# A graph layer and an expert layer on one core: where the zero fill of the token slots is issued, the order of TensorE in a step, and the node update's activation

## The chip, the core and the metric

The kernel runs on one core of a Trainium2 chip. The core has five engines that run side by side and wait for each other by semaphores: TensorE (PE; its weight loads are shown as PEld), VectorE (DVE), ScalarE (ACT), GpSimd (POOL) and SyncE (SP). SyncE, ScalarE and GpSimd can issue DMA transfers, each into a queue of its own; all queues are served by the same 16 DMA engines. The metric is device time in microseconds (us) of one execution, the median of several runs.

## The reference

The input is 3,125 nodes of 256 numbers and 53,125 edges. Two layers follow each other:

```python
_x = x @ W_down + b_down                                   # x is the normed input, 64 columns
l0_pair = _x[j] * rbf_r * factor_r                         # one row for each edge
agg0 = segment_sum(l0_pair, i); agg1, aggh = the same times 5 and times 3 factors
l0_node = _x * agg0 @ W_up0 + b_up0
l1_node = sum(square(_x * agg1 @ W_up1)); lh_node = sum(square(_x * aggh @ W_uph))
h = silu(layernorm(concat(l0_node, l1_node, lh_node) @ W_n1 + b_n1))
x = x + (h @ W_n2 + b_n2 + normed input)
H = gelu(layernorm(x) @ W1 + b1)                           # 1024 columns
probs = softmax(H @ Wg + bg); e = argmax(probs)            # 8 experts
x = x + probs[e] * (H @ Wd[e] + bd[e])
```

The silu, u times the logistic function of u, is the activation that the change touches.

## The kernel before

**Edges (start to about 624 us).** Edges are worked in 26 chunks of 16 tiles of 128. For each chunk TensorE counts the rank of each edge within its bucket of nodes (`ranks`, `carry`, L842), spreads distances (L815) and gathers the source rows (L865); VectorE builds one-hots and row numbers (`places`, `rows_of`) and multiplies the fields (L1314, L1318); GpSimd scatters the chunk's 16 tiles into the array `sorted_edges` in memory, one indirect DMA for a tile (L511). The buffers of a chunk are two, so chunk c can be filled only after the scatter of chunk c-2 has landed. From chunk 12 on (`LATE`) the sums of the parts that are already sorted run beside it: SyncE loads a slot tile (`load_slots`, L385, a ring of four), VectorE makes its one-hot (`slot_hot`, L1334 and L1338), TensorE sums it (`slot_sums`, L885). How many sums follow each chunk is fixed by the table `DUE_AT`: six after each of the chunks 12 to 17, seven after 18 and 19, four or five later. In the same loop ScalarE issues, after its work for chunk 13 and for chunk 16, two DMAs that write zeros into `sorted_tokens` (`msrt`, L688), the array into which GpSimd scatters the tokens by expert much later (L538).

**The fused stage (about 628 to 949 us).** The 25 node tiles go through one pipeline that is written out by `stages`: step n runs each function for tile n minus its lag, in a fixed order on each engine. On TensorE a full step holds `sums(0)` and `sums(1)` (L946, the last part of the edges of tile n, in two halves through one bank), `up` (L968, tile n-2), `n1` (L977, n-3), `gate` (L1031, n-7), `lift(0)` and `lift(1)` (L1004, n-6), `turn_h` and `turn_x` (L780, n-4 and n-5), `n2` (L997, n-4) and `logits` (L1038, n-7). SyncE loads the node tile's edges into a ring of three (`load_last`, L433): the load for tile t goes out when `sums(1)` of tile t-3 is done, and VectorE needs it in `hot` of tile t, in step t-1. `n1` waits for the first two of ScalarE's `squares` (L695, L696), which follow `up` at once; `n2` waits for ScalarE's copy `turned_h` (L709), which follows `turn_h` at once. VectorE's step is `pairx` (L1478), `hot` (L1460, L1464), `add_last(0)` (L1471), the two row norms (L1497 to L1525, with GpSimd's power L524 and L526 between, then L1534 to L1540), `add_last(1)` and `norms` (L1485). ScalarE's step is `squares`, `gathered`, `turned_h`, `gelu(0)`, `silu` (L705), `gelu(1)` and `turned_x`. Where Silu and Gelu follow each other, the program holds an ACT_TABLE_LOAD between them.

**Routing and experts (949 us to the end).** VectorE places the tokens, GpSimd scatters them (L538), and 29 slots of 128 tokens go through the expert.

Of the kernel before, what the change touches and what calls it, by code (L numbers as in the profile page):

```python
# [7 lines left out]
ALU = mybir.AluOpType  # L8
ACT = mybir.ActivationFunctionType
# [38 lines left out]
PIECES = 4  # L48
LATE = 12
# [29 lines left out]
def gnn_moe(nc, x, src, dst, dst_row, dst_at, edge_rows, w_down, b_down, w_up0, b_up0, w_up1, w_uph,  # L79
            w_n1, b_n1, ln_g, ln_b, w_n2, b_n2, w1, b1, wg, bg, wd, bd, out):  # L80
    ctx = ExitStack()
    with ctx:
# [24 lines left out]
        def take_work(n):  # L107
# [166 lines left out]
            nx_ready up_ps left_sb up_sb red_sb n1_ps n1_read ln_m ln_e ln_r ln_v hid_v sil_in sil_out th_ps th_sb y_ps y_read  # L274
# [73 lines left out]
        def _(sp):  # L348
# [90 lines left out]

            def fused():  # L440
                for t in range(NT):
                    load_last(t)
                    if t == RING:
                        load_w1()

            def general():
                def spill_rows(h, t):
                    if not (isinstance(h, int) and h == 0 and t == 0):
                        sp.wait_ge(s["sp_v"], 2 * (h * STEP + t))
                    sp.dma_start(sp_row, edge_rows.rearrange("(h p t) c -> p h t c", p=L, t=STEP)[:, bass.ds(h, 1), t, :]  # L450
                                 .rearrange("p h c -> p (h c)")).then_inc(s["sp_ld"], 16)

                load_w1()
                for t in range(STEP):
                    spill_rows(0, t)
                with sp.Fori(1, NSUB) as h:
                    for t in range(STEP):
                        spill_rows(h, t)
# [27 lines left out]
        def _(gp):  # L486
# [48 lines left out]
            gp.wait_ge(s["zfill_m"], 32)  # L535
# [28 lines left out]
        def _(act):  # L564
# [114 lines left out]
            for c in range(LATE, CHUNKS):  # L679
                fields(c)  # L680
                if c + 1 < CHUNKS:
                    picks(2 * c + 2)
                    picks(2 * c + 3)
                for n in due(c):
                    copy_sums(n)
                if c in (13, 16):
                    n0 = (MSLOTS + 1) * (c - 13) // 3
                    act.dma_start(msrt.rearrange("(p a) r -> p (a r)", p=L).rearrange("p (n c) -> p n c", c=MREC // 2)[:, n0:n0 + MSLOTS + 1, :],  # L688
                                  zeros[:, 0:MREC // 2].unsqueeze(1).broadcast_to([L, MSLOTS + 1, MREC // 2])).then_inc(s["zfill_m"], 16)
# [11 lines left out]

            def silu(t, par):
                act.wait_ge(s["sil_in"], t + 1)
                act.wait_ge(s["th_ps"], t + 1)
                act.activation(hs[par], u[par], ACT.Silu).then_inc(s["sil_out"], 1)  # L705

            def turned_h(t, par):
                act.wait_ge(s["th_ps"], t + 1 + 2)
                act.activation(ht[par], ps[5][:, 0:D].rearrange("p (k n) -> p k n", k=2), ACT.Copy).then_inc(s["th_sb"], 1)  # L709
# [63 lines left out]
        def _(pe):  # L773
# [266 lines left out]
            def fused():  # L1040
                stages((((0, sums(0), 0), (2, up, 0)),
                        ((3, n1, 0), (7, gate, 0), (6, lift(0), 0), (4, turn_h, 0)),
                        ((4, n2, 0), (7, logits, 0)),
                        ((0, sums(1), 0), (6, lift(1), 0), (5, turn_x, 0))))
# [79 lines left out]
        def _(dve):  # L1124
# [432 lines left out]

            def take_g(t, par):
# [3 lines left out]
            def fused():  # L1562
                stages((((1, pairx, 0),), ((-1, hot, 0),), ((0, add_last(0), 0), (3, norm_in, 5)),
                        ((3, norm_out, 2), (0, add_last(1), 0), (2, norms, 0))))
# [39 lines left out]
            def general():  # L1604
# [5 lines left out]
                def tile(t, par):  # L1610
                    pairx(t, par, general=True)
                    norms(t, par)
                    for n_, h, f in ((2 * t, (t, par), None), (2 * t + 1, None, (t, par))):
                        rows_in(n_, h, f)
                        rows_out(n_, h, f)
# [167 lines left out]
```

## Time and profile before

| what | value |
|---|---|
| median of 3 runs | 1231.85 us (1226.98 to 1234.87) |
| profiled execution, its own time | 1228.04 us |
| its span | 1226.0 us |
| mean granted TensorE clock | 0.773 |
| PE busy | 849.4 us |
| DVE busy | 711.9 us |
| POOL busy | 494.5 us |
| ACT busy | 420.8 us |

The span is what the profiler saw from the first to the last instruction; the profiled execution's own time is 2.04 us longer. Busy shares are means over stages of different kinds, so what an edit is worth has to be read from the stage in which it lies. In a timeline row the number in brackets is how long the engine stood idle before the row, and the name behind the arrow what ended the wait.

### The profile page before, as it was taken

The page shows a single profiled execution, that of the slowest core. Times are in us where ns is not written, and L with a number is a line of the kernel's source. Part 1 is how long each engine was busy: PE and PEld are TensorE (multiplying, and loading weights), DVE is VectorE, ACT ScalarE, POOL GpSimd, SP SyncE. Part 2 cuts the span into 40 slices and gives each one's busy share as a digit, 9 for nine tenths or more (in the row PEclk, how much of TensorE's full clock was granted, in tenths as well). Part 3 has the DMA queues.
Part 4 walks back from the last instruction along what each step waited for, and adds up shares of the span by engine and source line. Part 5 has one row for each costly group of instructions (what it writes and reads, how often), then busy time and mean ns, then how long its engine had stood idle before and what let it go on. Part 6 is the DMA issues. An engine that isn't in the chain of part 4 may idle for free.

```text
span 1226.0 us, 21780 instructions
## 1 busy us (share of the span) xinstructions
PE 849.4 (69%) x7430; PEld 700.4 (57%) x7431; DVE 711.9 (58%) x1827; ACT 420.8 (34%) x981; POOL 494.5 (40%) x538
## 2 busy tenths in 40 slices
PE   2565742436747478766647899999987039999996
PEld 2454432325536366555525677777776039999895
DVE  6878687576758577888756776776652201111111
ACT  2232421212312222313002566666665014444331
POOL 0567777777757746577720111011010521111111
PEclk9855765555757655666656999999999569999999
DMA  9787485674865944443231110110071331112110
GB/s 259 203 205 201 105 211 143 138 188 119 176 168 142 221 111 113 123 119 102 80 95 30 31 31 21 31 31 22 11 254 55 129 121 52 46 51 57 49 50 18
DMA packets 113307, 132.23 MB, mean 108 GB/s; under 512 B 44799, under 2 KB 84309, under 8 KB 113079
## 3 DMA queue, kind: packets, MB, share of 16 engines
q1 hardware_dynamic: 73799, 88.54, 27.6%
q0 software_dynamic: 16704, 25.54, 6.7%
q10 hardware_dynamic: 22704, 16.86, 6.2%
q8 instruction: 58, 0.95, 0.3%
q14 instruction: 42, 0.34, 0.1%
HBM read 68.13 MB, written 63.40 MB: 107 GB/s over the span
## 4 chain that ended last, share of the span: by engine, by line
PE 56%; DVE 17%; issue 11%; DMA 6%; POOL 5%; ACT 5%; ACTq 0%; POOLq 0%; SPq 0%; DVEq 0%
PE bank L1004 16%; PE bank L885 10%; PE bank L1103 8%; POOL sorted_edges L511 5%; DMA recs<-sorted_edges 3%; PE bank L977 3%; PE bank L968 3%; DVE arena L1278 3%; PE bank L946 3%; PE bank L842 2%; PE bank L865 2%; DVE work L1289 2%; PE bank L997 2%; DVE work L1294 1%; PE bank L780 1%
## 5 line engine op out<-in xcount | busy, mean ns | idle before, releaser
L511 POOL DMA_INDIRECT sorted_edges<-work x416 | 410.3, 986 | 208.8 <-issue 172.5
L1004 PE MATMUL bank<-work,w_sb 128*128 128x128 f32 x1728 | 212.4, 279 | 4.9 <-ACT work L752 2.9
L1004 PEld LDWEIGHTS bank<-work,w_sb 128*128 128x128 f32 x1728 | 202.7, 193 | 15.8 <-issue 10.9
L885 PE MATMUL bank<-recs,w_sb 80*64 80x144 f32 (+2 forms) x912 | 112.8, 423 | 71.5 <-DVE arena L1348 27.0
L721 ACT ACTIVATE arena<-bank,b1c 128x128 f32<-128x128 f32 x432 | 119.9, 377 | 122.1 <-PE bank L1004 121.8
L885 PEld LDWEIGHTS bank<-recs,w_sb 80*64 80x64 f32 (+2 forms) x912 | 93.2, 208 | 87.5 <-issue 87.5
L524 POOL TENSOR_SCALAR v<-mv 128x2 f32<-128x2 f32 x27 | 10.4, 387 | 277.9 <-DVE mv L1519 235.3
L1721 DVE TENSOR_TENSOR work<-bank,arena 128x256 f32<-128x256 f32 x29 | 12.3, 425 | 170.4 <-PE bank L1103 170.4
L543 POOL DMA_INDIRECT out_x<-work,oix x29 | 28.5, 984 | 197.7 <-DVE work L1723 183.1
L1103 PE MATMUL bank<-arena 128*128 x464 | 104.8, 379 | 0.0
L602 ACT ACTIVATE arena<-bank,from_p 128x1024 bf16<-128x1024 f32 x52 | 57.7, 1110 | 135.4 <-PE bank L815 118.5
L1278 DVE TENSOR_SCALAR arena<-keys,arena 128x101 bf16<-128x101 bf16 x416 | 99.3, 339 | 0.1
L1103 PEld LDWEIGHTS bank<-arena 128*128 128x128 f32 x464 | 86.0, 190 | 10.5
L815 PE MATMUL bank<-arena,identb 52*128 52x512 bf16 x104 | 45.0, 527 | 65.9 <-ACT arena L602 65.9
L842 PE MATMUL bank<-arena,uppb 128*128 128x101 bf16 x416 | 42.1, 273 | 67.5 <-DVE work L1289 67.5
L1338 DVE TENSOR_TENSOR recs<-bank,w_sb 80x1152 f32<-80x1152 f32 (+2 forms) x57 | 77.3, 1356 | 11.8 <-PE bank L885 10.2
L842 PEld LDWEIGHTS bank<-arena,uppb 128*128 128x128 bf16 x416 | 31.5, 131 | 78.7 <-DVE work L1289 73.9
L865 PEld LDWEIGHTS bank<-arena 128*128 128x128 bf16 x1248 | 60.3, 123 | 22.6 <-issue 18.4
L865 PE MATMUL bank<-arena 128*128 128x64 bf16 x1248 | 64.3, 229 | 3.6 <-DMA arena<-pair_table_parts 3.6
L1289 DVE TENSOR_TENSOR work<-bank,arena 128x808 f32<-128x808 f32 x52 | 51.6, 992 | 21.8 <-PE bank L842 21.0
L630 ACT ACTIVATE arena<-bank 128x288 f32<-128x288 f32 x50 | 17.8, 408 | 124.8 <-PE bank L885 124.8
L606 ACT ACTIVATE arena<-arena 128x1024 bf16<-128x1024 bf16 x52 | 54.9, 1057 | 1.7
(209 smaller groups left out, 1333.7 us busy)
## 6 DMA issues: line engine op xcount, KB each, us to landing
arena<-in_edge_rows SPq DMA_DIRECT2D x26, 584.0 KB, 5.0
sorted_edges<-work SPq DMA_DIRECT2D x8, 1850.0 KB
sorted_tokens<-work ACTq DMA_DIRECT2D x2, 4240.5 KB, 32.2
arena<-in_L_ffn_Wd SPq DMA_DIRECT2D x8, 1024.0 KB, 12.6
arena<-sorted_tokens SPq DMA_DIRECT2D x29, 257.0 KB, 2.7
arena<-sorted_edges SPq DMA_DIRECT2D x25, 296.0 KB, 2.8
sorted_edges<-work POOLq DMA_INDIRECT x416
w_sb<-sorted_edges SPq DMA_DIRECT2D x19, 296.0 KB
```

The source lines that it names most:

```text
L511: gp.indirect_dma_start(out=srt[:, :], out_offset=bass.IndirectOffsetOnAxis(ap=posi[:, c * CHUNK + t:c * CHUNK + t + 1], axis=0), in_=rec[ ...
L602: act.activation(away[n % 2], halves[:, :, :].rearrange("p b e -> p (b e)"), ACT.Abs, bias=from_p[:, :]).then_inc(s["abs_v"], 1)
L606: act.activation(pick[n].rearrange("p t e -> p (t e)"), away[n % 2], ACT.Relu, bias=1.0, scale=-1.0).then_inc(s["pick_v"], 1)
L721: done = act.activation(out_[:, lo + m, :], ps[bank][:, m * L:(m + 1) * L], ACT.Gelu, bias=b1c[:, lo + m:lo + m + 1])
L842: done = nc.tensor.matmul(rank, m[:, :], onehot[:, par * CHUNK + k * STEP + t, 0:NK], start=False, stop=True, skip_group_check=True)
L865: done = nc.tensor.matmul(ps[5 + n % 2][:, t * P:(t + 1) * P], pick[n][:, t, :], xwin[n][:, j, :], start=(j == 0), stop=(j == 2))
L885: done = nc.tensor.matmul(ps[3 + q // 2][h * P:(h + 1) * P, q % 2 * BW:(q % 2 + 1) * BW], sl_ring[n % SL_RING][0:CAPS[part], b, 0:P], sl_o ...
L1004: done = nc.tensor.matmul(out_[:, m * L:(m + 1) * L], w1_sb[:, k, (lo + m) * L:(lo + m + 1) * L], a[:, k, :], start=(k == 0), stop=(k == 1))
L1103: done = nc.tensor.matmul(ps[6 + par][:, 0:D], hh2[par][:, m, :], wd_sb[:, bass.ds(ex * (HID // L * D) + m * D, D)], start=(m == 0), stop= ...
L1278: done = dve.tensor_scalar(onehot[:, c % 2 * CHUNK + t, 0:NK], keys[:, :], pairf[:, col:col + 1], val[:, col:col + 1], ALU.is_equal, ALU.mult)
L1289: dve.tensor_tensor(prod[:, cols, 0:NK], ps[0][:, 0:NK].unsqueeze(1).broadcast_to([L, STEP, NK]), own_, ALU.mult).then_inc(s["rank_read"], 1)
L1338: dve.tensor_tensor(*nine).then_inc(s["sl_ohs"], 1)
```

## The change

Three edits, in one diff. First, the zero fill of `sorted_tokens` leaves ScalarE's queue and its chunks 13 and 16; it is cut into eight pieces and issued by SyncE in the fused stage, one piece behind each of the ring loads of tiles 5 to 12. Second, TensorE's step has another order: `gate` stands ahead of `n1`, and `sums(1)` stands between `turn_h` and `n2`. Third, silu(u) is made as half of u times (1 + tanh(u/2)): ScalarE's `silu` becomes a Tanh with scale 0.5, VectorE gets a new instruction `swish` (tanh plus one, times u) in the next step behind `pairx`, and the factor one half is put into ScalarE's copy `turned_h`.

```diff
+PIECES_M = 8
 ...
+            def clear_tokens(piece):
+                n0, n1 = (2 * (MSLOTS + 1) * n // PIECES_M for n in (piece, piece + 1))
+                sp.dma_start(msrt.rearrange("(p a) r -> p (a r)", p=L).rearrange("p (n c) -> p n c", c=MREC // 2)[:, n0:n1, :],
+                             zeros[:, 0:MREC // 2].unsqueeze(1).broadcast_to([L, n1 - n0, MREC // 2])).then_inc(s["zfill_m"], 16)
+
             def fused():
                 for t in range(NT):
                     load_last(t)
                     if t == RING:
                         load_w1()
+                    if 0 <= t - RING - 2 < PIECES_M:
+                        clear_tokens(t - RING - 2)
 ...
-            gp.wait_ge(s["zfill_m"], 32)
+            gp.wait_ge(s["zfill_m"], 16 * PIECES_M)
 ...
-                if c in (13, 16):
-                    n0 = (MSLOTS + 1) * (c - 13) // 3
-                    act.dma_start(msrt.rearrange("(p a) r -> p (a r)", p=L).rearrange("p (n c) -> p n c", c=MREC // 2)[:, n0:n0 + MSLOTS + 1, :],
-                                  zeros[:, 0:MREC // 2].unsqueeze(1).broadcast_to([L, MSLOTS + 1, MREC // 2])).then_inc(s["zfill_m"], 16)
 ...
-                act.activation(hs[par], u[par], ACT.Silu).then_inc(s["sil_out"], 1)
+                act.activation(hs[par], u[par], ACT.Tanh, scale=0.5).then_inc(s["tanh_out"], 1)
 ...
-                act.activation(ht[par], ps[5][:, 0:D].rearrange("p (k n) -> p k n", k=2), ACT.Copy).then_inc(s["th_sb"], 1)
+                act.activation(ht[par], ps[5][:, 0:D].rearrange("p (k n) -> p k n", k=2), ACT.Copy, scale=0.5).then_inc(s["th_sb"], 1)
 ...
-                        ((3, n1, 0), (7, gate, 0), (6, lift(0), 0), (4, turn_h, 0)),
-                        ((4, n2, 0), (7, logits, 0)),
-                        ((0, sums(1), 0), (6, lift(1), 0), (5, turn_x, 0))))
+                        ((7, gate, 0), (3, n1, 0), (6, lift(0), 0), (4, turn_h, 0)),
+                        ((0, sums(1), 0), (4, n2, 0), (7, logits, 0)),
+                        ((6, lift(1), 0), (5, turn_x, 0))))
 ...
+            def swish(t, par):
+                dve.wait_ge(s["tanh_out"], t + 1)
+                dve.scalar_tensor_tensor(hs[par], hs[par], 1.0, u[par], ALU.add, ALU.mult).then_inc(s["sil_out"], 1)
+
 ...
-                stages((((1, pairx, 0),), ((-1, hot, 0),), ((0, add_last(0), 0), (3, norm_in, 5)),
+                stages((((1, pairx, 0), (4, swish, 0)), ((-1, hot, 0),), ((0, add_last(0), 0), (3, norm_in, 5)),
```

TensorE, part of one full step of the fused stage, before (the names of L968, L977 and the others stand above):

```order
L968 MATMUL bank<-arena,wup 128x256 x2
L977 MATMUL bank<-wn,work 128x256 x3
L1031 MATMUL bank<-arena,wgs 32x128 x8
L1004 MATMUL bank<-work,w_sb 128x128 x8
L780 MATMUL bank<-ident,work 128x128 x2
L997 MATMUL bank<-wn,work 128x256 x2
L1038 MATMUL bank<-fours,g 128x8
L946 MATMUL bank<-arena 64x144 x4
```

The same part with the change; line numbers are 7 higher (L975 is `up`, L984 `n1`, L1038 now `gate`, L1011 `lift`, L787 the turns, L953 `sums`, L1004 now `n2`, L1045 `logits`):

```order
L975 MATMUL bank<-arena,wup 128x256 x2
L1038 MATMUL bank<-arena,wgs 32x128 x8
L984 MATMUL bank<-wn,work 128x256 x3
L1011 MATMUL bank<-work,w_sb 128x128 x8
L787 MATMUL bank<-ident,work 128x128 x2
L953 MATMUL bank<-arena 64x144 x4
L1004 MATMUL bank<-wn,work 128x256 x2
L1045 MATMUL bank<-fours,g 128x8
```

The eight instructions of `gate` have moved ahead of `n1`, and the four of `sums(1)` ahead of `n2`; nothing is added or removed.

SyncE, the start of the fused stage, before (L433 is a ring load, L438 the load of W1, L464 and L466 the experts' loads):

```order
L433 DMA arena<-sorted_edges 128x592 x4
L438 DMA w_sb<-in_L_ffn_W 128x2x1024
L433 DMA arena<-sorted_edges 128x592 x21
L329 UNCONDITIONAL_BRANCH
L464 DMA arena<-in_L_ffn_bd 128x2048
```

With the change (L434 is the ring load, L443 a piece of the fill):

```order
L434 DMA arena<-sorted_edges 128x592 x4
L439 DMA w_sb<-in_L_ffn_W 128x2x1024
L434 DMA arena<-sorted_edges 128x592 x2
L443 DMA sorted_tokens<-work 128x8x257
L434 DMA arena<-sorted_edges 128x592
L443 DMA sorted_tokens<-work 128x8x257
```

A piece stands between each ring load and the next one, eight times, in the queue that carries the loads.

VectorE at the turn from one full step to the next, before (L1485 is `norms`, L1478 `pairx`, L1460 and L1464 `hot`):

```order
L1471 TENSOR_TENSOR arena<-arena,bank 128x288
L1485 TENSOR_REDUCE work<-arena 128x128 x2
L1478 TENSOR_TENSOR arena<-arena,xT 128x4x9x16
L1460 TENSOR_TENSOR arena<-arena,iota_w 128x128
L1464 TENSOR_TENSOR arena<-arena 128x1152
```

With the change:

```order
L1478 TENSOR_TENSOR arena<-arena,bank 128x288
L1492 TENSOR_REDUCE work<-arena 128x128 x2
L1485 TENSOR_TENSOR arena<-arena,xT 128x4x9x16
L1567 SCALAR_TENSOR_TENSOR work<-work 128x256
L1467 TENSOR_TENSOR arena<-arena,iota_w 128x128
L1471 TENSOR_TENSOR arena<-arena 128x1152
```

The one row more is `swish`. On ScalarE the two L688 DMAs are gone, and of the ACT_TABLE_LOADs of the fused stage one is left, ahead of the first Gelu.

## Rows read from the trace of the kernel before

**Rows 1.** Busy time by stretch: us, PE, PEld, DVE, ACT, POOL, PEclk, DMA share, GB/s.
```profile
322.50:354.70 32.20, 13.33 (x158) 10.56 (x157) 16.24 (x32) 6.18 (x12) 19.54 (x20) 0.66 0.99 210
...
366.30:386.70 20.40, 14.54 (x180) 11.26 (x181) 18.81 (x40) 6.73 (x13) 15.52 (x17) 0.83 0.52 133
```

**Rows 2.** The DMA issues of the page: count, KB each, us to landing.
```profile
sorted_tokens<-work ACTq DMA_DIRECT2D x2, 4240.5 KB, 32.2
...
arena<-sorted_edges SPq DMA_DIRECT2D x25, 296.0 KB, 2.8
```

**Rows 3.** The chain of waits: start us, us, what it waited through.
```profile
329.51 18.57 DMA recs<-sorted_edges
...
412.77 17.77 DMA recs<-sorted_edges
```

**Rows 4.** Timeline of PE, first count of chunks 13 to 18 (start, us, work).
```profile
299.79 0.86 PE L842 MATMUL bank<-arena,uppb 128*128 128x101 bf16 x8
...
321.99 0.68 PE L842 MATMUL bank<-arena,uppb 128*128 128x101 bf16 x8
...
357.13 0.86 PE L842 MATMUL bank<-arena,uppb 128*128 128x101 bf16 x8
...
376.94 0.55 PE L842 MATMUL bank<-arena,uppb 128*128 128x101 bf16 x8
...
400.49 0.69 PE L842 MATMUL bank<-arena,uppb 128*128 128x101 bf16 x8
...
434.59 0.86 PE L842 MATMUL bank<-arena,uppb 128*128 128x101 bf16 x8
```

**Rows 5.** Timeline of POOL: first scatters of chunk 14 and of chunk 18.
```profile
335.39 0.98 POOL L511 DMA_INDIRECT sorted_edges<-work  x1 [0.30 <-issue]
...
443.28 0.98 POOL L511 DMA_INDIRECT sorted_edges<-work  x1 [14.74 <-DVE work L1318]
```

**Rows 6.** Timeline of PE over one full step of the fused stage.
```profile
780.81 0.71 PE L946 MATMUL bank<-arena 128*64 128x144 f32 x8
...
783.45 1.53 PE L977 MATMUL bank<-wn,work 128*128 128x256 f32 x6 [0.53 <-ACT arena L696]
784.92 0.65 PE L1031 MATMUL bank<-arena,wgs 128*32 128x128 f32 x16
785.49 2.05 PE L1004 MATMUL bank<-work,w_sb 128*128 128x128 f32 x16
...
788.23 1.13 PE L997 MATMUL bank<-wn,work 128*128 128x256 f32 x4 [0.47 <-ACT work L709]
...
789.41 0.71 PE L946 MATMUL bank<-arena 128*64 128x144 f32 x8
...
792.26 0.71 PE L946 MATMUL bank<-arena 128*64 128x144 f32 x8
```

**Rows 7.** Timeline of DVE: two steps without PE waits, then a full one.
```profile
670.11 0.75 DVE L1478 TENSOR_TENSOR arena<-arena,xT 128x576 f32<-128x576 f32 x1
...
679.42 0.74 DVE L1478 TENSOR_TENSOR arena<-arena,xT 128x576 f32<-128x576 f32 x1
...
788.43 0.48 DVE L1534 SCALAR_TENSOR_TENSOR work<-work,r,bet 128x256 f32<-128x256 f32 x1 [1.00 <-POOL r L526]
```

**Rows 8.** Groups of ScalarE by line: count, busy us, mean ns, idle before.
```profile
L705 ACT ACT_TABLE_LOAD x23 | 29.5, 1283 | 0.4
```

**Rows 9.** Timeline of PE, first full gate and last steps, idle in brackets.
```profile
691.87 1.53 PE L977 MATMUL bank<-wn,work 128*128 128x256 f32 x6 [1.21 <-ACT arena L696]
...
907.88 1.53 PE L977 MATMUL bank<-wn,work 128*128 128x256 f32 x6 [1.04 <-ACT arena L696]
...
918.20 0.65 PE L1031 MATMUL bank<-arena,wgs 128*32 128x128 f32 x16 [0.77 <-ACT arena L721]
...
927.05 0.65 PE L1031 MATMUL bank<-arena,wgs 128*32 128x128 f32 x16 [2.17 <-ACT arena L721]
...
935.05 0.64 PE L1031 MATMUL bank<-arena,wgs 128*32 128x128 f32 x16 [1.33 <-ACT arena L721]
```

More of the change, by code:

```diff
@@ L273, in gnn_moe @@
             sl_oh sl_ohs sl_ps sl_cp sl_add x_b oh_w ohs_ready agg_ps agg_sb
-            nx_ready up_ps left_sb up_sb red_sb n1_ps n1_read ln_m ln_e ln_r ln_v hid_v sil_in sil_out th_ps th_sb y_ps y_read
+            nx_ready up_ps left_sb up_sb red_sb n1_ps n1_read ln_m ln_e ln_r ln_v hid_v sil_in tanh_out sil_out th_ps th_sb y_ps y_read
             xf_ready tx_ps tx_sb h_ps h_sb g4_ps g4_sb g_ps g_read
@@ L453, in general @@
                 load_w1()
+                for piece in range(PIECES_M):
+                    clear_tokens(piece)
                 for t in range(STEP):
@@ L1612, in tile @@
                     norms(t, par)
-                    for n_, h, f in ((2 * t, (t, par), None), (2 * t + 1, None, (t, par))):
-                        rows_in(n_, h, f)
-                        rows_out(n_, h, f)
+                    rows_in(2 * t, (t, par), None)
+                    rows_out(2 * t, (t, par), None)
+                    swish(t, par)
+                    rows_in(2 * t + 1, None, (t, par))
+                    rows_out(2 * t + 1, None, (t, par))
                     take_g(t, par)
```

## The prediction

> **What bounds the kernel now.** I read the stretches first, then the DMA issues, the chain of waits, and the timelines of TensorE, GpSimd and VectorE where the chain runs. Two places matter to this change.
>
> The first is the edge stage between 322 and 435 us. ScalarE issues each half of the zero fill as one transfer of 4240.5 KB that takes 32.2 us to land [rows 2]. In the stretch of the first half the DMA engines are busy at 0.99 of their time; in a like stretch without a fill at 0.52 [rows 1]. The chain of waits passes in just these two stretches through the landing of a slot tile, once for 18.57 and once for 17.77 us [rows 3]; the ring loads of about the same kind (296 KB) land in 2.8 us elsewhere [rows 2]. So here the bound is a load that stands in a crowd of fill packets: the slot's one-hot waits for it, the slot sum for the one-hot, and the next chunk's counts are behind that sum on TensorE.
>
> The second is the fused stage. A full step lasts 792.26 − 780.81 = 11.45 us [rows 6]. TensorE is idle in it twice: 0.53 us ahead of `n1`, waiting for ScalarE's squares, and 0.47 us ahead of `n2`, waiting for ScalarE's copy; everything else in the step follows without a gap. So TensorE's own work, 11.45 − 0.53 − 0.47 = 10.45 us, is the floor, and two ScalarE latencies stand on top of it.
>
> **The fill, taken out of the edge stage.** From one chunk's first count to the next I read 22.19 us for chunk 13, 35.14 for 14, 19.81 for 15, 23.55 for 16 and 34.10 for 17 [rows 4]; all five carry six slot sums. The three without a fill have a mean of 21.85. If chunks 14 and 17 come down to that, 13.29 + 12.25 = 25.5 us go. With each of the two at the slowest clean chunk (23.55) it is 22.1, at the fastest (19.81) 29.6.
>
> What is late next there is GpSimd. Its scatters follow each other at 0.98 + 0.30 us [rows 5], so 16 of them take 16 × 1.29 = 20.6 us for a chunk. Chunk 14's first scatter stands at 335.39; without any gap chunk 18's could come at 335.39 + 4 × 20.6 = 417.8 instead of 443.28 [rows 5], that is 25.5 us earlier. The scatter therefore permits the sum at this point, but hardly more; ahead of chunk 18 it waits 14.74 us for VectorE, so it is not the bound today. I take 25.5, and keep 22 and 29.6 as the ends. ScalarE's two issue instructions cost nothing; it waits for TensorE in those chunks anyway.
>
> **The fill, put into the fused stage.** A piece is an eighth of the whole, 2 × 4240.5 / 8 = 1060 KB, at the slow rate of the crowded stretch 32.2 / 4 = 8.0 us. SyncE issues it behind the ring load of tile t and a step ahead of the next ring load. With the new order `sums(1)` of tile t−3 ends some 7 us into its step; the load that it releases is needed at `hot` of tile t, about 1.4 us into step t−1: 3.4 + 10.45 + 1.4 = 15 us later, against 2.8 us for landing. So even with a whole piece ahead of it (8.0 + 2.8 = 10.8) a load is in time. I cost this at nothing; the cover is the ring of three, and it is gone when a piece takes about 10 us or more in every step. GpSimd's wait for the fill is met two hundred us before it is reached.
>
> **TensorE's order.** `gate` now fills the wait ahead of `n1`: it occupies TensorE for 785.49 − 784.92 = 0.57 us [rows 6], against 0.53 to cover. Its own input, `gelu(1)` of the step before, is ready: that Gelu follows `lift(1)`, and `sums(0)` and `up` lie between. `sums(1)`, some 0.65 to 0.71 us [rows 6], fills the 0.47 us ahead of `n2`. It needs `add_last(0)`, which VectorE has finished before `n1` ends. So a full step should take 10.45 us. Full steps are those that contain every function: n = 8 to 24, 17 of them, 17 × 1.00 = 17.0 us.
>
> **Tanh and swish.** ScalarE's Tanh replaces a Silu of the same size and none of its 46 table loads in this stage remain but one (23 ahead of Silu [rows 8], as many again ahead of Gelu by the order, 1283 ns each); in a full step they lie in time in which ScalarE would wait for TensorE, so this is worth nothing there. VectorE gets one instruction more, priced by L1534, an operation of the same kind and size: 0.48 us [rows 7]. Where VectorE ran without waiting for TensorE a step took 679.42 − 670.11 = 9.31 us [rows 7], GpSimd's power included; with `swish` 9.79, still 0.66 under 10.45. `turn_h` needs the swish about 6 us into the step, and it is done after about 1.5. No cost in full steps.
>
> **The two ends of the stage.** In the first step with a gate the squares are late by table loads, and TensorE waits 1.21 us [rows 9]; with the 0.47 of that step and of the step before this gives 2.1 back, while in two filling steps, which VectorE bounds, `swish` takes 2 × 0.48: +1.2. At the end, 0.53 goes in the step n = 25, 1.04 in n = 26, and the 2.17 ahead of a gate falls to the 1.33 seen without table loads, 0.84; a gate that had `n1` in front of it waited 0.77 and now has not, so it waits 1.33, −0.56 [rows 9]. Together +1.8.
>
> **Sum.** 25.5 + 17.0 + 1.2 + 1.8 = 45.5 us from the profiled execution's 1228.04 gives 1182.5. That execution lies 3.8 us below the median of the runs shown, so from the median it would be 1186.4. I predict 1184.
>
> **Rivals.**
> *The scatter takes part of it back.* For: its pace, 20.6 us a chunk, is nearly that of a clean chunk, and chunk c's buffers wait for the scatter of c−2. Against: the 14.74 us idle ahead of chunk 18. If half of the 25.5 is lost, the time is 1197. Chance 0.16.
>
> *VectorE becomes the bound of the full step.* For: `add_last(1)`, `norms`, `pairx` and `swish` now follow each other without a gap. Against: the 9.31 us step. If the step comes to 11.0, 17 × 0.55 us of the gain are missing, and the time is 1193. Chance 0.12.
>
> *The stalls of chunks 14 and 17 are not the fill's* and stay: 17.0 + 1.2 + 1.8 = 20 us remain, 1210. Against: the DMA share and both landings. Chance 0.04.
>
> *Slower: SyncE's queue becomes the bound of the fused stage.* The ring load of tile t+1 stands behind a piece in the same queue. A step then lasts at least as long as a piece and a load. With 10.45 us steps nothing is lost up to some 10 us a piece; for the kernel to lose 1% (12 us) on top of the 45.5 gained, eight steps must be longer by 7.2 us each, so a piece must take over 17 us. For: in the crowded stretch slot loads took 18 us, so a small load can be held up by fill packets. Against: 32.2 us for four times a piece's bytes, with other traffic beside it; the fused stage has little of that. Time if so: above 1244. Chance 0.03. The Trainium skill's page "DMA: Bandwidth & Descriptors" (section on queues, rings and completion order) bears on this rival: each DMA engine takes packets in turn from the queues that have work, but works through one queue in ring order. By that rule the fill in ScalarE's queue only shared the engines with the slot loads, and in SyncE's queue a load has to wait for the whole piece ahead of it. The trace shows the sharing (0.99 busy [rows 1]) and no case of the second, which the sum above allows for.
>
> My forecast has 0.62, with a range of its own from 1174 (late gain 29.6, fused 22, from the fastest run) to 1195 (22 and 15, from the median). The last 0.03 is for a gain beyond that.
>
> **Range and chances.** From 1173 to 1201 takes in my case and the two of part gains. One per cent, about what can be told from no change in this kernel, is 12.3 us. All but the slower rival, and a rest of 0.03 for gains that vanish elsewhere, are faster by more: 0.94 faster, 0.03 within, 0.03 slower.
>
> **What would show it.** Right: first counts of chunks 14 and 17 some 20 to 24 us ahead of the next chunk's; no landing of over 10 us in the chain there; chunk 18's first scatter near 418; full steps of 10.4 to 10.5 us with no idle ahead of `n1` and `n2`; one table load in the fused stage; ring loads still landing long before `hot`. Wrong: GpSimd without any gap from chunk 14 on and the edge stage's end less than 20 us earlier; a wait of TensorE for VectorE in each full step; `hot` waiting for a ring load in steps 4 to 12.

## The result, and the profile after

The change takes 1171.99 us (median of 4 runs, 1171.51 to 1175.37) where the kernel before, run beside it, takes 1230.57 (4 runs): a ratio of 0.953, with an interval of [0.949, 0.957]. I had predicted 1184 with a range that ended at 1173, so the change gained more than I allowed for, by 1 us at the range's end. The profiled execution of the change took 1175.37 us against the 1182.5 to which the sum led; that execution was the longest of its four, while the one of before, with 1228.04, lay 2.5 us below the median of the runs. Between the two profiles 52.7 us went; my sum had 45.5.

The table cuts the span into stages, by the starts of groups in TensorE's timeline. "Edges" runs to the first `sums(0)`, "filling" from there to `up` of step 8, "step" is a sixteenth of the time from there to `up` of step 24, "end" runs from there to the last `logits`, and the last column is routing and experts together. All in us.

| run | edges | filling | step | end | rest |
|---|---|---|---|---|---|
| before | 630.57 | 70.74 | 11.45 | 63.67 | 277.85 |
| change | 603.72 | 71.21 | 10.04 | 59.81 | 278.18 |
| difference | −26.85 | +0.47 | −1.405 (x16: −22.49) | −3.86 | +0.33 |

**The edge stage.** The busy time of the same two stretches as in [rows 1] (us, PE, PEld, DVE, ACT, POOL, clock, DMA share, GB/s):

```profile
322.50:354.70 32.20, 24.51 (x271) 20.49 (x270) 27.18 (x56) 10.99 (x17) 23.44 (x24) 0.66 0.47 127
366.30:386.70 20.40, 16.83 (x168) 13.98 (x166) 16.87 (x35) 6.57 (x12) 15.81 (x16) 0.58 0.51 133
```

The DMA share of 0.99 has become 0.47, and VectorE's busy time in the first stretch has gone from 16.24 to 27.18. The longest landing of a slot tile on the chain between 290 and 450 us is now this one (start, us, what), in place of the 18.57 and 17.77 of [rows 3]:

```profile
398.84 4.81 DMA recs<-sorted_edges
```

TensorE's timeline, first counts of chunks 14, 15, 17 and 18, as in [rows 4] (start, us, work; where a row has fewer than x8, the view's window ended in it, and only the start is read):

```profile
318.22 0.55 PE L849 MATMUL bank<-arena,uppb 128*128 128x101 bf16 x8
...
341.65 0.61 PE L849 MATMUL bank<-arena,uppb 128*128 128x101 bf16 x5
...
385.79 0.43 PE L849 MATMUL bank<-arena,uppb 128*128 128x101 bf16 x3
...
406.82 0.36 PE L849 MATMUL bank<-arena,uppb 128*128 128x101 bf16 x4
```

Chunk 14 takes 23.43 us instead of 35.14, chunk 17 21.03 instead of 34.10. From the first count of chunk 13 (297.36) to that of chunk 18 it is 109.46 us, against 134.80 before: 25.3 less. GpSimd's timeline, the first scatters of chunks 14, 18 and 19, as in [rows 5]:

```profile
335.20 0.98 POOL L521 DMA_INDIRECT sorted_edges<-work  x1 [0.30 <-issue]
...
419.25 0.98 POOL L521 DMA_INDIRECT sorted_edges<-work  x1 [0.30 <-issue]
...
442.00 0.98 POOL L521 DMA_INDIRECT sorted_edges<-work  x1 [2.46 <-DVE work L1325]
```

64 scatters lie between the first two rows, 1.31 us each: GpSimd goes from chunk 14 to the end of chunk 18 with one pause of 1.77 us, so it has next to no room left there. That it now sets the pace is not shown: the chain of waits between 290 and 450 us names GpSimd nowhere, and in the last row GpSimd itself waits 2.46 us for VectorE.

**The fused stage.** The DMA issues of the page, as in [rows 2] (count, KB each, median us to landing; six of the eight pieces have this size, two are a little larger):

```profile
arena<-sorted_edges SPq DMA_DIRECT2D x25, 296.0 KB, 2.9
...
sorted_tokens<-work SPq DMA_DIRECT2D x6, 1028.0 KB, 7.3
```

TensorE over one full step, as in [rows 6]:

```profile
684.34 0.71 PE L953 MATMUL bank<-arena 128*64 128x144 f32 x8
684.98 1.47 PE L975 MATMUL bank<-arena,wup 64*128 64x64 f32 x16
686.38 0.64 PE L1038 MATMUL bank<-arena,wgs 128*32 128x128 f32 x16
686.98 1.53 PE L984 MATMUL bank<-wn,work 128*128 128x256 f32 x6
688.35 1.95 PE L1011 MATMUL bank<-work,w_sb 128*128 128x128 f32 x16
690.14 0.38 PE L787 MATMUL bank<-ident,work 128*128 128x128 f32 x2
690.45 0.71 PE L953 MATMUL bank<-arena 128*64 128x144 f32 x8
691.09 1.13 PE L1004 MATMUL bank<-wn,work 128*128 128x256 f32 x4
692.06 0.28 PE L1045 MATMUL bank<-fours,g 128*128 128x8 f32 x2
692.20 2.03 PE L1011 MATMUL bank<-work,w_sb 128*128 128x128 f32 x16
694.07 0.38 PE L787 MATMUL bank<-ident,work 128*128 128x128 f32 x2
694.38 0.71 PE L953 MATMUL bank<-arena 128*64 128x144 f32 x8
```

No row carries a bracket: both waits are gone, as predicted. But the step lasts 694.38 − 684.34 = 10.04 us, not 10.45. VectorE in two steps, as in [rows 7]: `pairx` starts in each, and the one wait for TensorE between them is the bracket in the middle row.

```profile
685.13 0.76 DVE L1485 TENSOR_TENSOR arena<-arena,xT 128x576 f32<-128x576 f32 x1
...
688.55 0.43 DVE L1504 TENSOR_TENSOR work<-bank,bn 128x256 f32<-128x256 f32 x1 [0.37 <-PE bank L984]
...
695.18 0.74 DVE L1485 TENSOR_TENSOR arena<-arena,xT 128x576 f32<-128x576 f32 x1
```

So VectorE has 0.37 us a step to spare; it is not the bound, but nearly. On ScalarE the group of Silu's table loads [rows 8] is gone, and the loads ahead of Gelu, 34 in the whole kernel before, are 12 (count, busy us, mean ns, idle before):

```profile
L728 ACT ACT_TABLE_LOAD x12 | 15.4, 1283 | 12.8 <-PE bank L1110 12.7
```

At the end of the stage the gate that had waited 0.77 and the one that had waited 2.17 [rows 9] both wait 1.33, and the wait of 1.04 ahead of `n1` is gone:

```profile
865.02 0.65 PE L1038 MATMUL bank<-arena,wgs 128*32 128x128 f32 x16 [1.33 <-ACT arena L728]
...
874.32 0.64 PE L1038 MATMUL bank<-arena,wgs 128*32 128x128 f32 x16 [1.33 <-ACT arena L728]
```

### The profile page after: what moved, and what is told of

It reads as the page before. It is cut to its first block, busy times and chain, and to the rows that moved or that the text cites. A ratio compares the mean times of both kernels' runs of the same rounds, so it can differ in the third digit from the quotient of the medians.

```text
span 1173.6 us, 21766 instructions
## 1 busy us (share of the span) xinstructions
PE 839.8 (72%) x7430; PEld 702.8 (60%) x7431; DVE 720.7 (61%) x1852; ACT 360.6 (31%) x936; POOL 494.4 (42%) x538
## 4 chain that ended last, share of the span: by engine, by line
PE 58%; DVE 20%; issue 11%; POOL 5%; DMA 3%; ACT 2%; ACTq 0%; POOLq 0%; DVEq 0%; SPq 0%
PE bank L1011 17%; PE bank L892 11%; PE bank L1110 8%; POOL sorted_edges L521 4%; DVE arena L1285 4%; PE bank L984 3%; PE bank L975 3%; PE bank L953 3%; DVE work L1296 3%; PE bank L849 2%; PE bank L1004 2%; PE bank L872 2%; DVE work L1301 2%; PE bank L787 1%; DVE work L1325 1%
## 5 line engine op out<-in xcount | busy, mean ns | idle before, releaser
L1011 PE MATMUL bank<-work,w_sb 128*128 128x128 f32 x1728 | 211.5, 279 | 4.9 <-ACT work L759 2.9
L1011 PEld LDWEIGHTS bank<-work,w_sb 128*128 128x128 f32 x1728 | 206.5, 195 | 9.2 <-issue 3.0
L892 PE MATMUL bank<-recs,w_sb 80*64 80x144 f32 (+2 forms) x912 | 116.1, 434 | 66.0 <-DVE arena L1355 28.9
L892 PEld LDWEIGHTS bank<-recs,w_sb 80*64 80x64 f32 (+2 forms) x912 | 97.0, 215 | 81.6 <-issue 81.6
L534 POOL TENSOR_SCALAR v<-mv 128x2 f32<-128x2 f32 x27 | 10.4, 387 | 253.1 <-DVE mv L1526 210.3
L1110 PEld LDWEIGHTS bank<-arena 128*128 128x128 f32 x464 | 86.0, 190 | 10.5
L1296 DVE TENSOR_TENSOR work<-bank,arena 128x808 f32<-128x808 f32 x52 | 51.6, 993 | 19.9 <-PE bank L849 19.1
L953 PE MATMUL bank<-arena 128*64 128x144 f32 x400 | 41.4, 331 | 16.0 <-DVE arena L1478 8.3
```

What stands on the lines that cost most here:

```text
L892: done = nc.tensor.matmul(ps[3 + q // 2][h * P:(h + 1) * P, q % 2 * BW:(q % 2 + 1) * BW], sl_ring[n % SL_RING][0:CAPS[part], b, 0:P], sl_o ...
L953: done = nc.tensor.matmul(ps[0][h * P:(h + 1) * P, q * BW:(q + 1) * BW], ring[t % RING][:, b, 0:P], ohs[par][:, b, :, :].rearrange("p k w ...
L1011: done = nc.tensor.matmul(out_[:, m * L:(m + 1) * L], w1_sb[:, k, (lo + m) * L:(lo + m + 1) * L], a[:, k, :], start=(k == 0), stop=(k == 1))
L1110: done = nc.tensor.matmul(ps[6 + par][:, 0:D], hh2[par][:, m, :], wd_sb[:, bass.ds(ex * (HID // L * D) + m * D, D)], start=(m == 0), stop= ...
L1296: dve.tensor_tensor(prod[:, cols, 0:NK], ps[0][:, 0:NK].unsqueeze(1).broadcast_to([L, STEP, NK]), own_, ALU.mult).then_inc(s["rank_read"], 1)
```

## The experiments

They are in three groups, each group on one chip. The stages of each, as in the table above (us), with its ratio to the kernel before on the same chip:

| run | edges | filling | step | end | rest | ratio |
|---|---|---|---|---|---|---|
| fill alone | 601.68 | 70.82 | 11.45 | 65.26 | 280.56 | 0.981 [0.976, 0.985] |
| order alone | 629.21 | 73.55 | 10.145 | 64.85 | 277.57 | 0.984 [0.979, 0.990] |
| tanh alone | 628.82 | 69.34 | 11.45 | 61.46 | 282.20 | 1.000 [0.997, 1.002] |
| change again | 604.41 | 65.98 | 10.04 | 59.83 | 277.91 | 0.955 [0.951, 0.959] |
| gate moved, tanh | 636.40 | 69.59 | 10.68 | 60.44 | 277.69 | one run, 1216.75 us |
| sums(1) moved, tanh | 633.56 | 71.78 | 10.81 | 60.82 | 278.18 | one run, 1219.07 us |
| two pieces | 609.05 | 71.54 | 10.04 | 59.82 | 278.62 | 0.958 [0.955, 0.961] |
| old start | 606.20 | 62.81 | 10.04 | 59.83 | 282.09 | 0.952 [0.949, 0.955] |
| Silu back | 608.59 | 69.84 | 10.16 | 64.81 | 280.44 | 0.960 [0.956, 0.964] |
| change, five rounds | 607.22 | 67.80 | 10.04 | 59.83 | 277.29 | 0.950 [0.947, 0.952] |
| old start, five rounds | 609.61 | 63.85 | 10.04 | 59.84 | 278.34 | 0.950 [0.947, 0.953] |

**The fill alone.** Against the kernel before; the functions and waits are those of the change:

```diff
+                    if 0 <= t - RING - 2 < PIECES_M:
+                        clear_tokens(t - RING - 2)
...
-                if c in (13, 16):
```

> Only the fill is moved; order and activation are those of before. Theory A (the stalls of chunks 14 and 17 are the fill's crowd, the pieces in the fused stage are hidden): first sums of the fused stage 25 to 27 us earlier, full step still 11.45 us in the steps that carry a piece, total 1230.6 - 26 = 1204 us. Rival B (the pieces cost something behind the ring loads): the edge stage gains the same, but the steps 2 to 10 of the fused stage are longer, total 1208 us or more.

1203.18 us beside 1227.13. The edge stage ends 28.9 us earlier than in the profile of before, somewhat more than theory A said, and the full step is 11.45 as before: the eight pieces cost the step nothing.

**The order alone.** Against the kernel before:

```diff
-                        ((3, n1, 0), (7, gate, 0), (6, lift(0), 0), (4, turn_h, 0)),
-                        ((4, n2, 0), (7, logits, 0)),
-                        ((0, sums(1), 0), (6, lift(1), 0), (5, turn_x, 0))))
+                        ((7, gate, 0), (3, n1, 0), (6, lift(0), 0), (4, turn_h, 0)),
+                        ((0, sums(1), 0), (4, n2, 0), (7, logits, 0)),
+                        ((6, lift(1), 0), (5, turn_x, 0))))
```

> Only TensorE's order is changed; Silu with its table loads and the fill are those of before. Theory A (a covered wait gives back more than the idle time in brackets, because what follows a wait starts slower too): full step 10.05 us as in the changed kernel, total about 23 us less, 1207 us. Rival B (the 0.4 us a step that I had not counted come from ScalarE's missing table loads): full step 10.4 to 10.5 us, total about 1213 us.

1208.07 us. The step is 10.145, so the order alone gives 1.30 of the 1.405 us, near theory A's 10.05 and clear of rival B's 10.4; the edge stage is unchanged within what runs of one program differ.

**The tanh alone.** Against the kernel before, with `swish` and the factor in `turned_h` as in the change:

```diff
-                act.activation(hs[par], u[par], ACT.Silu).then_inc(s["sil_out"], 1)
+                act.activation(hs[par], u[par], ACT.Tanh, scale=0.5).then_inc(s["tanh_out"], 1)
...
-                stages((((1, pairx, 0),), ((-1, hot, 0),), ((0, add_last(0), 0), (3, norm_in, 5)),
+                stages((((1, pairx, 0), (4, swish, 0)), ((-1, hot, 0),), ((0, add_last(0), 0), (3, norm_in, 5)),
```

> Only the activation is changed; order and fill are those of before. Theory A (table loads lie in time in which ScalarE waits): full step still 11.45 us, two to three us less in the last steps, total 1227 to 1230 us. Rival B (the table loads are worth 0.4 us a step): full step 11.05 us, total about 1221 us.

1226.92 us: no difference in time, and none in the step. The end of the stage is 2.2 us shorter (61.46 against 63.67), as theory A has it; that is too little for the whole to show.

**The change again**, beside these three, without an edit:

> The changed kernel once more, for a second profile. Theory A (the slow filling steps, 14.1 us for step 6, with short instructions at the low clock, are one state of two): in another profile step 6 takes about 10.5 us at the full clock and the span is 3 to 4 us shorter, near the median of 1172. Rival B (the new order always lets the clock fall there): the same 14 us again, total 1172 to 1175 us either way.

1170.35 us. Step 6, counted from its `up` to the next, took 12.57 us where the first profile has 13.57, not the 10.5 of theory A. The three edits alone took 24.0, 19.1 and 0.2 us from 1227.13, together 43.2; the change took 56.8. What the edits give together beyond their sum is taken up below, with Silu put back.

**Only the gate moved** (with the tanh, fill as before), then **only `sums(1)` moved**. Each is one half of the new order, against the order of before:

```diff
-                        ((3, n1, 0), (7, gate, 0), (6, lift(0), 0), (4, turn_h, 0)),
+                        ((7, gate, 0), (3, n1, 0), (6, lift(0), 0), (4, turn_h, 0)),
```

```diff
-                        ((4, n2, 0), (7, logits, 0)),
-                        ((0, sums(1), 0), (6, lift(1), 0), (5, turn_x, 0))))
+                        ((0, sums(1), 0), (4, n2, 0), (7, logits, 0)),
+                        ((6, lift(1), 0), (5, turn_x, 0))))
```

> gate ahead of n1, and the tanh; sums(1) and the fill stay as before. Theory A (what a group costs on entry, from its first matmul back to the last matmul before it, is longer than the idle time in brackets: 0.906 instead of 0.230 us for n1, and 0.10 us more inside lift(0) when the narrow gate stands right ahead of it): full step 11.45 - 0.77 = 10.68 us. Rival B (only the idle of 0.53 us goes): 10.92 us.

> sums(1) ahead of n2, and the tanh; gate and the fill stay as before. Theory A (entry costs of 0.746 instead of 0.216 us for n2, and lift(1) no longer behind the narrow sums): full step 11.45 - 0.64 = 10.81 us. Rival B (only the idle of 0.47 us goes): 10.98 us.

The first has a step of 10.680 us, the second of 10.810. In TensorE's timeline of the first, `n1` has lost its wait and `n2` has kept its own:

```profile
780.75 1.48 PE L968 MATMUL bank<-arena,wup 64*128 64x64 f32 x16
782.15 0.64 PE L1031 MATMUL bank<-arena,wgs 128*32 128x128 f32 x16
782.75 1.53 PE L977 MATMUL bank<-wn,work 128*128 128x256 f32 x6
784.12 1.95 PE L1004 MATMUL bank<-work,w_sb 128*128 128x128 f32 x16
785.91 0.38 PE L780 MATMUL bank<-ident,work 128*128 128x128 f32 x2
786.76 1.13 PE L997 MATMUL bank<-wn,work 128*128 128x256 f32 x4 [0.47 <-ACT work L709]
```

In that of the second it is the other way round:

```profile
781.01 1.48 PE L968 MATMUL bank<-arena,wup 64*128 64x64 f32 x16
783.01 1.53 PE L977 MATMUL bank<-wn,work 128*128 128x256 f32 x6 [0.53 <-ACT arena L696]
...
786.94 0.38 PE L780 MATMUL bank<-ident,work 128*128 128x128 f32 x2
787.25 0.71 PE L946 MATMUL bank<-arena 128*64 128x144 f32 x8
787.89 1.13 PE L997 MATMUL bank<-wn,work 128*128 128x256 f32 x4
```

Each edit takes exactly one bracket away. But the step falls by 11.449 − 10.680 = 0.769 us where the bracket says 0.53, and by 11.449 − 10.810 = 0.639 where it says 0.47. The two add up to 1.408, which is the change's 1.405. Both runs have the tanh, and the gate's half holds the 0.10 us that the order alone lacks: there, with Silu, `up` takes 1.51 us to the start of `gate`, here 1.41.

**Two pieces instead of eight**, each of four times the size, behind the ring loads of tiles 5 and 9. Against the change:

```diff
-PIECES_M = 8
+PIECES_M = 2
...
-                    if 0 <= t - RING - 2 < PIECES_M:
-                        clear_tokens(t - RING - 2)
+                    if t in (5, 9):
+                        clear_tokens((t - 5) // 4)
```

> The changed kernel with the fill in two pieces of 4240.5 KB, behind the ring loads of tiles 5 and 9 in SyncE's queue. Theory A (a load behind a piece in its own queue waits for the whole piece, and a piece of this size takes 20 to 32 us): the ring loads of tiles 6 and 10 land some 20 us after their issue, hot of tiles 6 and 10 waits up to 9 us each, total 1172 + 5 to 18 us. Rival B (packets of the two interleave, the load lands in 3 to 8 us): no wait at hot, total 1172 us.

1181.51 us on a chip on which before took 1233.2, and the same step as the change. A piece now takes 25.1 us to land, and the loads behind the pieces do come late. SyncE's issues (L443 a piece, L434 ring loads; the duration runs over all of a row):

```profile
623.31 0.44 SPq L443 DMA_DIRECT2D sorted_tokens<-work  x1
631.79 35.48 SPq L434 DMA_DIRECT2D arena<-sorted_edges  x4
667.31 0.44 SPq L443 DMA_DIRECT2D sorted_tokens<-work  x1
676.77 80.66 SPq L434 DMA_DIRECT2D arena<-sorted_edges  x9
```

and VectorE's `hot` of tiles 6 and 10, which need the loads right behind them:

```profile
648.69 0.29 DVE L1467 TENSOR_TENSOR arena<-arena,iota_w 128x128 f32<-128x128 f32 x1 [0.18 <-DMA arena<-sorted_edges]
...
692.85 0.29 DVE L1467 TENSOR_TENSOR arena<-arena,iota_w 128x128 f32<-128x128 f32 x1 [0.97 <-DMA arena<-sorted_edges]
```

The loads issued at 631.79 and 676.77 let `hot` start 16.9 and 16.1 us later, at the moment when the piece ahead of them is through (623.31 + 25.1 = 648.4, 667.31 + 25.1 = 692.4); such a load takes 2.9 in the profile of the change. This is the price that I had named for the slower rival. By the rule of the Trainium skill's page "DMA: Bandwidth & Descriptors" (section "Queues, rings and completion order"), that each DMA engine takes the descriptors of one queue in ring order, it should be so, and the trace agrees. It makes `hot` wait only 0.18 and 0.97 us, not the up to 9 of theory A, since `hot` needs the load 24.6 to 25.2 us after the piece was issued. A piece of 25 us just uses up that cover. Those of the change land in 7.2 to 8.4 us, and each of them has landed before SyncE issues the next ring load, 7.2 to 15.0 us behind it: in the change no load stands behind a piece at all.

The whole is longer all the same: 0.958 [0.955, 0.961], where the old start, next, has 0.952 [0.949, 0.955] on the same chip; that is 8 us, which theory A's total allows. The two waits are 1.15 us of it. The rest lies in the edges and the filling, where runs of one program differ as much, so no cause is shown.

**The old place of `sums(1)` in the first six steps only.** In the profile of the change step 6 takes 13.57 us instead of 10.56 (from `up` to the next `up`), behind an idle time of 2.24 us on TensorE which has taken the place of two shorter ones, 0.67 and 1.60 in the profile of before. Against the change, where `within` runs a function for the tiles from its first number up to its second:

```diff
-                        ((0, sums(1), 0), (4, n2, 0), (7, logits, 0)),
-                        ((6, lift(1), 0), (5, turn_x, 0))))
+                        ((0, within(sums(1), 6, NT), 0), (4, n2, 0), (7, logits, 0)),
+                        ((0, within(sums(1), 0, 6), 0), (6, lift(1), 0), (5, turn_x, 0))))
```

> The changed kernel, but with sums(1) in its old place behind n2 in steps 0 to 5 of the fused stage. Theory A (in step 5 the new order makes one idle of 2.24 us out of two shorter ones, after which the granted clock falls and step 6 takes 12.6 to 13.6 us): idle of 1.6 us in step 5, step 6 at the full clock with 10.1 to 10.5 us, total 2 to 3 us less than the changed kernel, 1168 to 1170 us. Rival B (the clock falls there for another reason): step 6 as long as in the changed kernel, same total.

Step 6 took 9.82 us and the filling 62.81, but the whole did not come out shorter than the change: 0.952 against 0.953 and 0.955. So I ran both again with more rounds, and Silu beside them.

**Silu back**, with the fill and the order of the change (`swish` and the factor in `turned_h` go too):

```diff
-                act.activation(hs[par], u[par], ACT.Tanh, scale=0.5).then_inc(s["tanh_out"], 1)
+                act.activation(hs[par], u[par], ACT.Silu).then_inc(s["sil_out"], 1)
```

> The fill pieces and the new order of TensorE, with Silu, its table loads and the old VectorE step in place of the tanh. Theory (the tanh is worth something only behind the new order, since gate now waits for gelu(1) directly and the table loads delay that): full step 10.14 us as in the run with the order alone, against 10.04 with the change, 17 x 0.10 = 1.7 us; the tail about 64.9 us against 59.8, that is 5.0; together 6 to 7 us longer than the change, a ratio to the kernel before of about 0.958. Rival (the tanh is worth nothing in any company, and what the three edits gain together beyond their sum is run variation): step and tail as with the change, ratio 0.953.

1187.09 us (1178.87 to 1188.7), 14.7 more than the change beside it (1172.41). The ratio, 0.960 [0.956, 0.964], excludes the rival, but the distance from the change on the same chip (0.950) is twice the 6 to 7 us of the theory. In the rows it is the gate, which now needs `gelu(1)` directly while Silu's two table loads delay it. TensorE in a full step, then two gates near the end of the stage:

```profile
840.95 1.47 PE L974 MATMUL bank<-arena,wup 64*128 64x64 f32 x16
842.46 0.64 PE L1037 MATMUL bank<-arena,wgs 128*32 128x128 f32 x16
...
852.61 0.64 PE L1037 MATMUL bank<-arena,wgs 128*32 128x128 f32 x16 [0.68 <-ACT arena L727]
...
884.65 0.64 PE L1037 MATMUL bank<-arena,wgs 128*32 128x128 f32 x16 [2.18 <-ACT arena L727]
```

`up` to `gate` is 1.51 us where the change has 686.38 − 684.98 = 1.40, and the end of the stage has waits of 0.68 and 2.18 where the change has none or 1.33. That is 16 x 0.115 + 4.98 = 6.8 us. About 1.6 of the 4.98 is TensorE's clock and no wait: behind the first wait of 2.18, at 872.91, the gate is shown with 1.08 us and `n1` with 2.71, where one step earlier it is 0.64 and 1.56, and the granted clock is 0.86 from there to the next gate. The fill alone and the order alone, with Silu as well, lose as much there; the kernel before, with the same waits, does not. The other 6.5 between the two profiles (1187.94 and 1174.63) lie in the edges, the filling and the experts, where runs of one program differ as much; I cannot say whether any of it is the tanh's.

**The change and the old start, five rounds each:**

> The change itself, unaltered, beside the kernel with the old place of sums(1) in the first six steps, on one chip. Theory: a ratio to the kernel before of 0.953, steps 0 to 6 slow at the clock's lower level in step 6 (12.6 to 13.6 us). Rival: as good a clock as the old start has, in which case the two do not differ.

> The change, with sums(1) at its old place in steps 0 to 5 only. Theory (the new order merges two short idles of step 5 into one of over 2 us, and the granted clock falls after it): step 6 stays at about 9.8 us instead of 12.6 to 13.6, which is 3 to 4 us less than the change on the same chip, a ratio to the change of 0.997. Rival (the gain is lost again, since the filling steps are bounded by VectorE): no difference from the change.

1172.41 and 1172.66 us: no difference, so the 3 to 4 us that the theory promised are not there. Step 6 took 11.17 us in the change and 12.83 with the old start. The busy time of step 6 in the two runs of the old start (the columns of [rows 1], each row from its own run, the first from the first run):

```profile
649.10:659.00 9.90, 9.37 (x83) 7.95 (x80) 8.65 (x19) 5.36 (x16) 1.11 (x2) 1.00 0.72 179
```

```profile
650.60:663.40 12.80, 12.28 (x80) 10.23 (x78) 9.63 (x20) 5.32 (x15) 1.11 (x2) 0.73 0.54 132
```

It is one program, with the same idle times of 0.85 and 1.60 us in the step before, and the granted clock was 1.00 in one run and 0.73 in the other. So step 6 can be slow without the merged idle time. That the merged one has no part in it is not shown: in the seven profiles with `sums(1)` in its new place step 6 took 11.17 to 13.80 us, in the six with the old place 9.82 to 10.56 in four, 11.91 and 12.83 in two. What decides it stays open.

## Why the prediction was wrong

The main mechanisms were right, and one size was not. A part of what that term lacked needs the tanh, which I had put at nothing there. Against the profiled executions, in us:

| term | predicted | measured |
|---|---|---|
| fill out of the edge stage | 25.5 | 26.85 |
| fill in the fused stage | 0 | 0 |
| full steps, 17 | 17.0 | 23.9 |
| tanh in full steps | 0 | 0 alone; with the new order 1.7, which stand in the line above |
| filling steps | 1.2 | −0.5 |
| last steps | 1.8 | 2.45 |

The steps from 8 to 23 measure 16 x 1.405 = 22.5, step 24 has the same 1.41, which I take out of the 3.86 of the end. With the 0.33 that the rest is longer and the 0.27 by which execution and span differ otherwise than before, the measured column gives 52.7.

**The step that failed is the floor of the full step.** I wrote that TensorE's own work is "11.45 − 0.53 − 0.47 = 10.45 us". The step measures 10.04, and 17 x 0.405 = 6.9 of the 7.1 us between the sum and the profile are there. Of these, 17 x 0.305 = 5.2 come with the order alone (10.145); for the other 1.7 `gate` must not wait for `gelu(1)`, and that takes the tanh. The bracket of a row counts from the end of the group before, and that end is modelled. A group that waits for nothing starts before it: in the step after, `up` starts at 684.98 and is shown for 1.47 us, to 686.45, but `gate` starts at 686.38; `n1` is shown to 688.51, and `lift(0)` starts at 688.35. What a group really takes is read from its start to the start of the next. (The Trainium skill's page "Perfetto Trace Analysis", section "Tensor Engine Instruction (MATMUL, LD_WEIGHTS)", says that the profiler computes such an end from the instruction's size and does not see it; the overlapping rows agree.) From [rows 6] and these rows of the same step before:

```profile
781.45 1.47 PE L968 MATMUL bank<-arena,wup 64*128 64x64 f32 x16
...
787.38 0.38 PE L780 MATMUL bank<-ident,work 128*128 128x128 f32 x2
...
789.20 0.28 PE L1038 MATMUL bank<-fours,g 128*128 128x8 f32 x2
...
790.06 2.05 PE L1004 MATMUL bank<-work,w_sb 128*128 128x128 f32 x16
791.95 0.38 PE L780 MATMUL bank<-ident,work 128*128 128x128 f32 x2
```

| start to next start | before | after |
|---|---|---|
| `up` | 2.00 (then the wait ahead of `n1`) | 1.40 |
| `n1` | 1.47 | 1.37 |
| `gate` | 0.57 | 0.60 |
| `lift(0)` | 1.89 (behind `gate`) | 1.79 (behind `n1`) |
| `turn_h` | 0.85 (then the wait ahead of `n2`) | 0.31 |
| `logits` | 0.21 | 0.14 |
| the other five | 4.46 | 4.43 |

The waits cost 0.60 and 0.54 us, not 0.53 and 0.47 (with Silu, in the order alone, 0.11 of the 0.60 stays, as `gate` is late itself), and another 0.27 us lies in `n1`, `lift(0)` and `logits`, which are shorter behind or ahead of their new neighbours. That each half of the order gives its own part (0.769 and 0.639) was shown by moving one at a time, and both steps were forecast from such sums before they ran; brackets alone give 11.449 − 0.53 = 10.92 and 10.98. Why a group that follows the narrow `gate` starts later was not tried. The wait ahead of `n2` could have been read before: `turn_x` is the same work as `turn_h`, waits for nothing, and took 792.26 − 791.95 = 0.31 us against 0.85.

**The edge stage was right**, by size and by cause: over all runs its mean is 606.3 us with the fill moved (8 runs, 601.68 to 609.61) and 631.7 with it in place (5 runs, 628.82 to 636.40), a difference of 25.4. It is 26.9 between the first two profiles, and 26.0 and 27.4 within the first two groups of experiments, each on its chip. Of the two signs that I gave against myself there, the first has come true, GpSimd goes almost without a gap, but the second has not: the stage ends 26.85 us earlier, not less than 20. Chunk 18's first scatter stands at 419.25, where I expected it near 418.

**VectorE as the bound** did not come, with 0.37 us to spare. The reserve that I had worked out, 0.66, was against a step of 10.45. **SyncE's queue** costs the change nothing, and with more room than my sum asked for: each piece has landed before the next load is issued. Pieces of four times the size make `hot` wait 0.18 and 0.97 us.

**The tanh** was right at zero by itself. I priced it in the old order only, where a late `gelu(1)` meets no one; the gate, moved ahead, waits for it. That made 0.10 us in each full step and 5.0 at the end (64.85 with the order alone, 59.81 with both). Part of the 5.0 my terms for the last steps had, and about 1.6 is the lower clock that the order alone shows there.

**The filling steps** were costed too closely. They took 65.98 to 71.21 us in three profiles of the change and 70.74 before; my 1.2 cannot be seen in this.

Of the 12.0 us between 1184 and the median of 1171.99, 7.1 lie between the sum and the profile, 1.5 between the sum and the 1184 that I chose, and 3.4 between the profiled execution, the longest of its four, and the median. With the 6.9 us of the full steps the forecast would have been 1177, inside its range. The 1174 that I gave as the lower end of my own case is a slip: 1226.98 − 29.6 − 22 is 1175.4.

## What to carry to other kernels

Price a wait by the start-to-start time of the same group with and without it, not by the idle time that a view prints: where the end of a group is modelled, the printed idle is too small, here by 0.07 us for each wait, and a new order can change what its neighbours take by more than that (0.27 us of a step of 11). A large background write can go where its own queue has time, from its issue to the need of the next load in that queue, less that load: here about 25 us, for pieces of 7.3. Price an edit in the order in which it will run: the tanh is worth nothing that the runs show in the old one and some 7 us of the profile in the new one.

## What was not expected of the hardware

The granted clock of TensorE differs between executions at one place of the program, and the time with it. In the profile of the change `n1` of one shape is shown with 1.53 us at 643.31 and with 2.90 us at 654.57, the two levels of 2.4 and 1.2 GHz. The two runs of the old start had 9.82 and 12.83 us in step 6 at 1.00 and 0.73. The experts, which no edit touches, took between 228.2 us (change, five rounds) and 233.3 (tanh alone); in their first 38 us the granted clock was 0.95 in the one and 0.87 in the other. In 2 of 13 profiles, both of the old start, the filling took under 64 us. In both the clock was 1.00 in step 3, where all other profiles have 0.50 to 0.81 but one, a profile of the change, which has 1.00 there and a filling of 65.98. The old start was still no faster as a whole; whether its clock is better for a reason, and why it brings nothing, stays open.
